# Eight factor matrices summed by accumulating DMAs from GpSimd's queue in a two-layer transformer kernel

**Trace summary.** How to read it: one execution, slowest core, us unless ns; L and a number is a source line. 1 busy time by engine, 2 the same in 40 slices (tenths; PEclk the granted TensorE clock), 3 DMA queues, 4 the chain that set the end, 5 groups by cost and what they waited for, 6 DMA issues and landing times. The chain is left out here.

```text
span 192.2 us, 3356 instructions; the slowest of 8 cores (186.3 to 192.2 us)
## 1 busy us (share of the span) xinstructions
PE 156.0 (81%) x1122; PEld 120.9 (63%) x1122; DVE 123.0 (64%) x254; ACT 102.4 (53%) x308; POOL 94.2 (49%) x93
## 2 busy tenths in 40 slices
PE   0226997796896993996998997399899999999994
PEld 0112574383875872687887965187677777777793
DVE  0703689899699899664853588704865571547761
ACT  2105787997686482337869548106385425416330
POOL 1206436665768967796569798703622250022000
PEclk9999999999999997599999999759999999999999
DMA  5769999229941241343800060000000000000001
GB/s 159 99 131 345 300 320 260 82 75 352 332 173 43 70 113 47 94 189 129 349 2 3 0 218 3 0 2 0 0 3 0 3 0 0 3 2 0 3 1 54
DMA packets 10896, 19.03 MB, mean 99 GB/s; under 512 B 1200, under 2 KB 7664, under 8 KB 10496
## 3 DMA queue, kind: packets, MB, share of 16 engines
q1 hardware_dynamic: 10304, 18.39, 29.9%
q10 hardware_dynamic: 576, 0.43, 1.6%
HBM read 18.56 MB, written 0.26 MB: 98 GB/s over the span
## 5 line engine op out<-in xcount | busy, mean ns | idle before, releaser
L374 POOL TENSOR_TENSOR prob<-prob,s_inv 128x512 f32<-128x512 f32 x16 | 17.0, 1063 | 35.4 <-DVE s_inv L1018 29.4
L354 POOL TENSOR_TENSOR rs<-ms,minus_half 128x4 f32<-128x4 f32 x12 | 15.4, 1281 | 9.9 <-DVE ms L946 9.4
L362 POOL TENSOR_TENSOR qr<-qc,qs 128x512 f32<-128x512 f32 x10 | 13.4, 1336 | 6.0 <-DVE qs L985 6.0
L607 ACT ACTIVATE prob<-s_ps,s_bias 128x128 f32<-128x128 f32 x32 | 11.4, 373 | 6.2 <-DVE s_bias L994 6.2
L620 ACT ACTIVATE probT<-t_ps 128x512 f32<-128x512 f32 x16 | 9.5, 596 | 8.3 <-PE t_ps L1401 8.2
L571 ACT ACTIVATE sq<-q_ps 128x128 f32<-128x128 f32 x48 | 12.6, 285 | 1.0 <-PE q_ps L113 1.0
L1413 PE MATMUL o_ps<-probT,vals 128*128 128x256 f32 x32 | 9.3, 418 | 3.1 <-DVE att_lo L1024 3.1
L398 POOL TENSOR_TENSOR qf<-qc,qs 128x256 f32<-128x256 f32 x8 | 6.1, 765 | 9.8 <-DVE qs L1085 9.7
L1374 PE MATMUL n_ps<-first,xn 128*128 128x128 f32 x10 | 2.5, 343 | 10.3 <-DVE xn L924 10.3
L417 POOL TENSOR_TENSOR wg_lo<-wg_raw,wg_hi 128x512 fp32r<-128x512 f32 x8 | 10.1, 1278 | 0.5 <-ACT wg_hi L731 0.5
L571 ACT ACTIVATION_READ_ACCUMULATOR sq<-q_ps 128x1 f32 x48 | 10.4, 217 | 0.0
(11 more groups left out here) (252 smaller groups left out, 494.7 us busy)
## 6 DMA issues: line engine op xcount, KB each, us to landing
mla_v<-in_mla_v SPq DMA_DIRECT2D x1, 2560.0 KB, 14.6
wq_raw<-in_wq SPq DMA_DIRECT2D x4, 512.0 KB, 12.1
wo_raw<-in_wo SPq DMA_DIRECT2D x4, 512.0 KB, 14.1
fac<-in_factors SPq DMA_DIRECT2D x7, 256.0 KB, 2.8
mla_q<-in_mla_q SPq DMA_DIRECT2D x1, 1280.0 KB, 7.7
mod_w<-in_mod_w SPq DMA_DIRECT2D x1, 1024.0 KB, 5.0
wg_raw<-in_w_inT SPq DMA_DIRECT2D x1, 1024.0 KB, 6.0
wg_raw<-in_w_upT SPq DMA_DIRECT2D x1, 1024.0 KB, 8.1
```

Of the source, the lines that this page charges most:

```text
L354: pool.tensor_tensor(rs[:, j % 2], ms[:, j % 2], minus_half[:, 0:G], ALU.pow).then_inc(s["rs_done"], 1)
L362: pool.tensor_tensor(qr[:, n % 2], qc[:], qs[:], ALU.add).then_inc(s["radd_done"], 1)
L374: pool.tensor_tensor(p, p, along(s_inv[:, v % 2, 0:blocks], 2, 512 // blocks), ALU.mult).then_inc(s["pn_done"], 1)
L607: last = act.activation(prob[:, b, k * P:(k + 1) * P], s_ps[:, k * P:(k + 1) * P], ACT.Exp, bias=s_bias[:, b, k:k + 1], scale=SCALE0, accu ...
```

**Old kernel.**

- median of 3 runs (slowest core): 194.91 us (193.68 to 202.72)
- span of the profiled execution: 192.2 us (cores 186.3 to 192.2)
- PE, DVE, ACT, POOL busy: 156.0, 123.0, 102.4, 94.2 us
- granted TensorE clock, both dies: 0.973, 0.970
- 65 to 70 us: PE, DVE, ACT, POOL busy of 5 us: 5.00, 4.06, 2.74, 4.83
- 70 to 75 us: PE, DVE, ACT, POOL busy of 5 us: 2.74, 5.00, 2.96, 3.48
- first reader of `fsum`: 96.7 us
- last addition into `fsum`: 83.1 us

**Task.**

```python
def _L0_ffn_ref(x, factors, bias):       # factors: (8, 256, 256)
    rank = factors.shape[0]
    mixed = jnp.einsum('btd,rde->bte', x, factors)
    mixed = mixed / math.sqrt(rank) + bias
    return mixed
...
x = x + _L0_xattn_ref(_layernorm(x, axis=-1), ctx_2048, ...)   # 16 heads, 4 key heads, rms norm, rope
x = x + _L0_ffn_ref(_layernorm(x, axis=-1), L0_ffn_factors, L0_ffn_bias)
x = x + _L1_xattn_ref(_layernorm(x, axis=-1), ctx_2048, itok_BxS_0_1023, ...)
x = x + _L1_ffn_ref(_layernorm(x, axis=-1), ...)
```

**Patch.** The first factor is loaded into `fsum` by SyncE, now ahead of `mla_q` and `mla_v`. The other seven are added to it in SBUF by DMAs that accumulate, issued by GpSimd one at a time: ahead of each issue GpSimd waits for the DMA before. The buffers `fac` and the additions are gone, and the steps `factor(1)` to `factor(7)` stand at other, mostly earlier places of GpSimd's list.

```diff
--- before.py
+++ after.py
@@ -73,13 +73,13 @@
 MH = F // FH
 
 SEMAPHORES = """ctx_in x_in tables_in ident_in vc_in ks_in vs_in wq_in0 wq_in1 wq_in2 wq_in3 wo_in0 wo_in1 wo_in2
-wo_in3 fac_in0 fac_in1 late_in wqr_in mla_q_in mla_v_in seg_in mod_in wb_in wg_in wd_in stored
+wo_in3 fsum_in fac_in late_in wqr_in mla_q_in mla_v_in seg_in mod_in wb_in wg_in wd_in stored
 halves_done masks_done tables_done kshi_done vshi_done kslo_done vslo_done wqhi_done wqhi2_done wqlo_done wohi_done wolo_done
 var_done0 var_done1 rstd_done0 rstd_done1 xn_done0 xn_done1 xT_ready0 xT_ready1
 xhi_done0 xhi_done1 xlo_done0 xlo_done1 xf_done0 xf_done1 x_done0 x_done1
 chunk_ready v_ready v_done sq_done ms_done rs_done qn_done rope_done radd_done tr_ready qt_done
 s_ready arg_done exp_done inv_done pn_done t_ready pt_done pv_ready ah_done al_done out_ready
-fadd_done f_ready0 f_ready1 bias_done0 bias_done1
+f_ready0 f_ready1 bias_done0 bias_done1
 job_ready wkr_done kv_act kv_rope kv_add kvT_done wqahi_done wqalo_done wn_done mask_done dve_step
 qc_ready0 qc_ready1 qchi_done0 qchi_done1 qclo_done0 qclo_done1
 q2_ready nope_done rope2_done add2_done tr2_ready q2t_done at_done
@@ -155,7 +155,6 @@
         wo_raw = wo_arena("wo_raw", 4096, [P, H, D])
         wd_hi, wd_lo = wo_arena("wd_hi", 0, [P, FC, D], F32R), wo_arena("wd_lo", 2048, [P, FC, D], F32R)
         wd_raw = wo_arena("wd_raw", 2048, [P, FC, D])
-        fac = sb("fac", [P, 2, CK, D])
         fsum = sb("fsum", [P, CK, D])
         bias = sb("bias", [P, D])
         wqah_arena, wqa_arena = arena("wqah_arena", H * P), arena("wqa_arena", H * P)
@@ -294,6 +293,7 @@
             weights(wkv[:, :, 0:KC], "wkvc", s["late_in"])
             sp.dma_start(late[:], dram["late"]).then_inc(s["late_in"], 16)
             sp.dma_start(wqr_raw[:], dram["wqr"].rearrange("k (h r) -> k h r", h=H)).then_inc(s["wqr_in"], 16)
+            sp.dma_start(fsum[:], dram["factors"][0].rearrange("(c p) n -> p c n", p=P)).then_inc(s["fsum_in"], 16)
             sp.dma_start(bias[:], dram["ffn_bias"].partition_broadcast(P)).then_inc(s["seg_in"], 16)
             sp.dma_start(seg_i[:], dram["seg"]).then_inc(s["seg_in"], 16)
 
@@ -301,13 +301,6 @@
             sp.wait_ge(s["v_ready"], 4)
             sp.dma_start(mla_q[:], dram["mla_q"]).then_inc(s["mla_q_in"], 16)
             sp.dma_start(mla_v[:], dram["mla_v"]).then_inc(s["mla_v_in"], 16)
-            for r in range(RANK):
-                if r >= 2:
-
-                    sp.wait_ge(s["fadd_done"], max(1, r - 2))
-                dst = fsum[:] if r == 0 else fac[:, r % 2]
-                sp.dma_start(dst, dram["factors"][r].rearrange("(c p) n -> p c n", p=P)).then_inc(s[f"fac_in{r % 2}"], 16)
-
             sp.wait_ge(s["job_ready"], 9)
             sp.dma_start(mod_w[:], dram["mod_w"]).then_inc(s["mod_in"], 16)
             sp.wait_ge(s["wmul_done"], 1)
@@ -374,11 +367,9 @@
                 pool.tensor_tensor(p, p, along(s_inv[:, v % 2, 0:blocks], 2, 512 // blocks), ALU.mult).then_inc(s["pn_done"], 1)
 
             def factor(r):
-                pool.wait_ge(s["fac_in0"], 16 * (r // 2 + 1))
-                pool.wait_ge(s["fac_in1"], 16 * ((r + 1) // 2))
-                if r >= 2:
-                    pool.wait_ge(s["fadd_done"], r - 1)
-                pool.tensor_tensor(fsum[:], fsum[:], fac[:, r % 2], ALU.add).then_inc(s["fadd_done"], 1)
+                pool.wait_ge(s["fsum_in"] if r == 1 else s["fac_in"], 16 if r == 1 else 16 * (r - 1))
+                pool.dma_start(fsum[:], dram["factors"][r].rearrange("(c p) n -> p c n", p=P), accum_op=ALU.add
+                               ).then_inc(s["fac_in"], 16)
 
             def add_bias(t):
 
@@ -438,30 +429,30 @@
             rope_add(3)
             chunk_rms(5)
             rope_add(4)
+            factor(1)
             chunk_rms(6)
             rope_keys2()
             chunk_rms(7)
+            factor(2)
             rope_add(6)
             normalize(0, 4)
             chunk_rms(8)
+            factor(3)
             rope_add(7)
             normalize(1, 4)
             chunk_rms(9)
-            factor(1)
+            factor(4)
             rope_add(8)
             normalize(2, 4)
             chunk_rms(10)
-            factor(2)
-            factor(3)
+            factor(5)
             rope_add(9)
             normalize(3, 4)
-            factor(4)
+            factor(6)
             chunk_rms(11)
-            factor(5)
             rope_add(10)
-            factor(6)
+            factor(7)
             rope_add(11)
-            factor(7)
             normalize(4, 4)
             clear_b()
             norm_weights(0)
@@ -1494,7 +1485,7 @@
 
             def ffn0(t):
                 pe.wait_ge(of("xf_done", t), 1)
-                pe.wait_ge(s["fadd_done"], RANK - 1)
+                pe.wait_ge(s["fac_in"], 16 * (RANK - 1))
                 for c in range(CK):
                     last = pe.matmul(n_half(t), xT_f[:, c, t], fsum[:, c], start=c == 0, stop=c == CK - 1)
                 last.then_inc(of("f_ready", t), 1)
```

**Effect.** The kernel now needs 2.4% more time.

The changed kernel took 198.06 us (median of 4 runs, 197.75 to 200.42) against 195.18 us before: a ratio of 1.0235, 95% interval 1.0179 to 1.029. It is slower, by about 4.6 us at that ratio (0.0235 x 195); whether by more than 2% the interval leaves open. The ratio leaves out executions in which the cores of one die ran at a lower granted clock, such as the 202.72 us among those of the kernel before, and so it is not the quotient of the two medians.

What follows compares the result with a forecast made beforehand. Between 45 and 95 us no single engine was taken to bound the kernel, but VectorE, TensorE and GpSimd passing chunks around, VectorE fullest. Sum: 194.9 - 2.5 (additions) + 1.5 (waits) = 193.9, predicted 193.8 us, range 189.8 to 199.5.

Steps and rivals of the forecast that it cites:

- within 2%: The predicted outcome class for the whole kernel, chance 0.52, against 0.22 for faster and 0.26 for slower by over 2%.
- the strongest counter-case: Accumulations landing in 7 us or more even alone delay GpSimd's rope additions and normalizations, some 5 us: 199.5 us; slower by over 2%: 0.26.
- the whole ring of engines: Between 45 and 95 us VectorE, TensorE and GpSimd pass chunks around; no single engine bounds the kernel, VectorE is fullest.
- the size of the wait: First accumulation beside mla_v lands after 5 to 8 us; second issue holds GpSimd 1 to 2 us, third up to 1.
- a plain factor that landed in 2.8 us: A factor's non-accumulating load in the kernel before, set against the first accumulation beside mla_v, expected at 5 to 8 us.
- the chunk order has some slack: Slack between the engines at 45 to 95 us lets only 1 to 2 us of GpSimd's waits reach the time.
- The gain: Seven additions leave GpSimd, 9.3 us of busy time; 2 to 3 us saved on the path, 2.5 in the sum.
- their collisions with VectorE: GpSimd additions stretch VectorE rope products from 0.41 to about 1.5 us; about 1.1 us each, two or three on the path.
- The issues: GpSimd's seven DMA issues each take about an addition's time at most; gain holds if descriptor generation doesn't collide likewise.

**Why the prediction was wrong.**

The forecast was 193.8 us and "within 2%", a small gain; the kernel went from about 195 to 198.06 us. The time lies inside the range of 189.8 to 199.5 us, but on the side to which the forecast gave the strongest counter-case, not the likeliest.

**The main cause.** Each accumulation into `fsum` must have landed before GpSimd issues the next, and GpSimd waits for that in its own list. The first accumulation was issued at 42.5 us, when `mla_q` and `mla_v` had just been issued on SyncE's queue; their rows of 10 and 20 KB filled the DMA engines until 57 us. It landed after 15.4 us, and GpSimd, and with it the whole ring of engines, stood still for 9.4 us (6.0 to 9.8 over the cores) ahead of the second issue. With each DMA adding into a buffer of its own, so that no issue waits for the one before, and everything else in place, the kernel took 190.36 us, ratio 0.9789 to the kernel before, where the change itself has 1.0235. The difference, 0.0446 or 8.7 us, is what waiting in line cost. It holds a part that no run separates: behind the standstill TensorE's granted clock read 0.50 of full speed from 57 to 65 us, where the kernel without waits had 1.00 from 55 to 65 us.

**The step that failed: the size of the wait.** The prediction named this wait and its cause, the company of `mla_v`, but guessed 5 to 8 us for the landing, 1 to 2 us of idle time, and 1 to 2 us on the path. Measured were 15.4 us, 9.4 us and about 8.7 us. That the company was the cause holds: with `mla_v` issued only behind it the first accumulation landed after 5.8 us. The guess started from a plain factor that landed in 2.8 us and let the company cost some factor of two. Two things made up the 15.4 us. The first packet started only 5.9 us after the issue, against 1.9 us behind most of the later issues; why is not shown. Then the packets took 9.2 us, against 1.9 us for the accumulation behind it: from 50 to 54 us the two queues got 55 and 54 packets, while their packets differed twentyfold in size. Cutting the rows of `mla_q` and `mla_v` to 2 KB, which also spread the issues of `mla_v` over 5.9 us, brought the packets to about 4 us but left the time before the first one at some 5.5 us; the landing came to 9.7 us, the wait to 3.75 us and the kernel to 195.98 us.
That the chunk order has some slack and lets only 1 to 2 us through failed too. VectorE had 10.8 us of idle time behind one rope addition: the same ring that the prediction described passes on nearly all of a stall this long, 8.7 of 9.4 us.

**The gain: right in kind, half in size.** The prediction counted 2 to 3 us for the additions, by way of their collisions with VectorE. With the additions cut to 8 columns the kernel before took 189.14 us, ratio 0.9761 (0.963 to 0.9891), which is about 4.7 us, and VectorE was busy 5.6 us less. Two collisions were seen, at 1.1 us each. Overlooked were three pieces of `wo_lo` on VectorE, 4.11 us beside an addition and the rope addition behind it and 1.88 us beside neither, and TensorE's granted clock of 0.50 from 75 to 80 us, which was 1.00 without the additions. How the 4.7 us divide among these is not shown.

**The issues.** They were taken to cost GpSimd as long as an addition at most: 1.24 us each against 1.33 us, right. Whether they collide with VectorE like the additions was left open, with the gain hanging on it. A rope product beside an issue took 0.42 us, where it otherwise takes 0.41 us. Two pieces of `wo_lo` beside an issue and the rope addition right behind it took 3.45 us where two others took 1.28 us, so one of the collisions stayed. On the whole, removing the additions and issuing without waits leaves nearly all of the gain, 0.9789 against 0.9761; the intervals overlap widely, so what the issues cost is too small to be told from nothing here.

**The counter-case.** It put 199.5 us on landings of 7 us or more even without company. The reason doesn't hold: after the first, the landings on the slowest core were 4.2 to 6.5 us, with a median of 4.3 us. What it says of GpSimd passing on its waits is what happened.

The sum as measured, from the ratios: additions -4.7 us, issues and transfers +0.6 us, waiting in line +8.7 us, together +4.6 us. Each of the three carries an uncertainty of 2.5 to 3.4 us by the intervals of the ratios, which come from separate comparisons, so only the first and the last are clear of noise.

**What stays open.** Moving `mla_v` behind the first accumulation (196.63 us) only passed the wait to the second, 7.06 us, and later places for the issues (198.98 us) brought 7.0 us in four waits and a late last factor. A kernel that computes the sum and keeps the gain of the freed additions was not found here: seven transfers one after another at 4 to 5 us each need about 30 us or more free of large loads, between 57 us and the reader at 97 us, in which `mod_w` loads as well.

**What to carry to other kernels.**

A DMA that must have landed before the same engine can go on is priced by its landing time in the company it will have, not by its issue or by its landing on idle DMA engines; look up which loads are in flight and how long their rows are, for here a transfer with small rows got one row in for each row of its neighbour, and waited longer for its first packet as well (5.9 us against 1.9 us). An in-line wait on an engine that others hand work to and take work from can cost the whole ring, and here moving the load or the issues only moved the wait. Before crediting the removal of GpSimd's two-input operations, look through all VectorE rows beside them for stretched durations, and through TensorE's granted clock behind its pauses: here the gain was about twice what the two collisions that met the eye amounted to.

**What the runs showed of the hardware that was not expected.**

An accumulating DMA costs GpSimd more than a plain one of the same shape: 1.24 against 0.78 us an issue; it also makes more packets, 1904 against 560 in all, and no run tells the two apart. The rope addition that comes right behind it mostly took 1.7 us where it takes 1.27 us behind a plain issue. Away from other large loads 256 KB landed at best after 4.0 us when they added and 3.0 us when they copied. The Trainium skill, page "DMA: Bandwidth & Descriptors", section "Anatomy of one DMA — SWDGE (gpsimd) path", has a fit of 2.0 us plus bytes / 436e3, an estimate of 2.6 us for this size; both measured values are above it.

After the standstill TensorE's granted clock read 0.50 of full speed, its lower level of 1.2 GHz, from 57 to 65 us, though work had come back at 60 us; in the kernel before, with TensorE busy 2.74 of 5 us from 70 to 75 us, it read 0.50 from 75 to 80 us.
